# A low-rank adapter and a recurrence on one core: the prologue in another order from B2 on

### What does this kernel compute?

```python
# x: 4 x 512 x 256; cond: 4 x 256; RANK = 8
c = layernorm(cond) * gamma + beta
w = gelu(c @ W1 + bias1) @ W2 + bias2                 # W2: 256 x 8192
a1, b1, a2, b2 = [t.reshape(B, D, R) for t in split(w, 4)]
u   = einsum('btd,bdr->btr', x, a2)
mid = gelu(einsum('btd,dl->btl', x, base_down) + einsum('btr,blr->btl', u, b2))
v   = einsum('blr,btl->btr', b1, mid)
x2  = x + x + einsum('btl,kl->btk', mid, base_up) + einsum('bkr,btr->btk', a1, v)
# recurrence over the 512 time steps
h   = tanh(x2[:, t] @ Wx + b + h @ Wh)                # 512 times
out = x2 + h
```

### What was edited?

In the prologue the filler products (`keep_busy`) are fewer, B2's second product stands ahead of u, and A1's second product is cut into its two halves, each behind its own load; the products of step 0 are split in two parts around A1's. The two products with b2d and a1d in the prologue become four 32x32 products each, straight from the factors; b2d and a1d are made in steps 3 to 7 of the recurrence. The queue waits for A1's last two loads before it loads x's other rows. In the last tile the products that bring x2's last rows are cut into halves of 64 columns and stand in steps 3 to 6.

```diff
-        EARLY_SUMS, X2_LAST, EARLY_TURN, EARLY_ROWS = TS - LAST + 1, 9, 11, 12
+        EARLY_SUMS, X2_LAST, EARLY_TURN, EARLY_ROWS = TS - LAST + 1, 3, 11, 12
...
             load_w2(A1)
+            sp.wait_ge(ld_w2[A1][1][0], 16)
+            sp.wait_ge(ld_w2[A1][1][1], 16)
             sp.dma_start(xb_sb[:].rearrange("p r d -> p (r d)"),
...
@@ VectorE
-            keep_rank(B2, 0)
-            spread(b2d, B2, 0).then_inc(b2d_ready, 1)
+            for c in range(2):
+                keep_rank(B2, c)
             dve.wait_ge(u_psum, 1)
             nc.vector.tensor_tensor(u0_sb[:], ...).then_inc(u_ready, 1)
-            keep_rank(B2, 1)
-            spread(b2d, B2, 1).then_inc(b2d_ready, 1)
             residue(0, 0)
-            keep_rank(B1, 0)
-            keep_rank(B1, 1)
+            for c in range(2):
+                keep_rank(B1, c)
             dve.wait_ge(b1T_psum, 2)
             nc.vector.tensor_copy(b1T[:, 1], turned(1)).then_inc(b1T_ready, 1)
+            keep_rank(A1, 0)
             dve.wait_ge(v0_psum, 1)
             nc.vector.tensor_tensor(v0_sb[:], ...).then_inc(v0_ready, 1)
-            for n in range(K2):
-                keep_rank(A1, n)
-                spread(a1d, A1, n).then_inc(a1d_ready, 1)
-                dve.wait_ge(up_psum, n + 1)
-                make_x2(n, 0, TS).then_inc(x2_first, 1)
+            dve.wait_ge(up_psum, 1)
+            make_x2(0, 0, TS).then_inc(x2_first, 1)
+            keep_rank(A1, 1)
+            dve.wait_ge(up_psum, 2)
+            make_x2(1, 0, TS).then_inc(x2_first, 1)
...
+            PLACING = {3: (a1d, A1, 0, a1d_ready), 5: (a1d, A1, 1, a1d_ready), 6: (b2d, B2, 0, b2d_ready),
+                       7: (b2d, B2, 1, b2d_ready)}
+            def place(dst, j, c, done):
+                spread(dst, j, c).then_inc(done, 1)
...
+                    if tile == 0 and i in PLACING:
+                        place(*PLACING[i])
@@ TensorE
+            def w_half_products(j, c, k):
+                pe.wait_ge(ld_w2[j][c][k], 16)
+                for e in range(NCH):
+                    last = nc.tensor.matmul(wbank(j, c)[Q * e:Q * (e + 1), :], gRep[:, k].rearrange("p b r -> p (b r)"),
+                                            w2_sb[:, k, j, HC * (NCH * c + e):HC * (NCH * c + e + 1)], start=False,
+                                            stop=(k == K2 - 1), skip_group_check=True)
+                if k == K2 - 1:
+                    last.then_inc(w_ready[j], 1)
...
+            def strip_products(j, n, rhs, ncol, done):
+                for e in range(NCH):
+                    rows = slice(Q * e, Q * (e + 1))
+                    last = nc.tensor.matmul(columns(bank[4 + n][rows, 0:ncol]), fac[j][rows, n], rhs[rows], start=False,
+                                            stop=True, skip_group_check=True)
+                last.then_inc(done, 1)
+
             def a1_first_product(n):
-                nc.tensor.matmul(columns(bank[4 + n][:, 0:B * BL]), a1d[:, P * n:P * (n + 1)], v0_sb[:], start=False,
-                                 stop=True, skip_group_check=True).then_inc(up_psum, 1)
+                pe.wait_ge(fac_ready[A1], n + 1)
+                strip_products(A1, n, v0_sb, B * BL, up_psum)
...
             bias_product(B2, 1)
-            keep_busy(4, 7)
             w_products(B2, 0)
             pe.wait_ge(fac_ready[A2], 2)
             turn_factor(A2, a2T_psum)
-            for c in range(2):
-                bias_product(B1, c)
+            bias_product(B1, 0)
+            w_products(B2, 1)
             pe.wait_ge(a2T_ready, 2)
...
             last.then_inc(u_psum, 1)
-            w_products(B2, 1)
...
+            bias_product(B1, 1)
             pe.wait_ge(u_ready, 1)
             for m in range(K2):
-                pe.wait_ge(b2d_ready, m + 1)
-                nc.tensor.matmul(columns(bank[4 + m][:, 0:B * T0]), b2d[:, P * m:P * (m + 1)], u0_sb[:], ...)
-                keep_busy(4, 6)
+                pe.wait_ge(fac_ready[B2], m + 1)
+                strip_products(B2, m, u0_sb, B * T0, mid_psum)
             w_products(B1, 0)
-            for c in range(2):
-                bias_product(A1, c)
+            bias_product(A1, 0)
...
             w_products(B1, 1)
-            keep_busy(7, 7)
+            bias_product(A1, 1)
+            keep_busy(3, 6)
...
-            def x2_last_rows(k):
-                nc.tensor.matmul(last_rows(k), x2T[:, k, (T - LAST) * B:T * B], ident[:], start=True, stop=False, ...)
+            def x2_last_rows(k, h):
+                cols = slice(P // 2 * h, P // 2 * (h + 1))
+                nc.tensor.matmul(last_rows(k)[:, cols], x2T[:, k, (T - LAST) * B:T * B], ident[:, cols], start=(h == 0),
+                                 stop=False, skip_group_check=True)
...
-            state_products(0, 0)
+            high_products(0, 0)
+            w_products(A1, 0)
             pe.wait_ge(b1T_ready, 2)
             for k in range(K2):
                 v0_product(k)
-            w_products(A1, 0)
-            keep_busy(6, 7)
+            w_half_products(A1, 1, 0)
             pe.wait_ge(v0_ready, 1)
-            pe.wait_ge(a1d_ready, 1)
             a1_first_product(0)
-            w_products(A1, 1)
+            w_half_products(A1, 1, 1)
+            rest_products(0, 0)
             pe.wait_ge(ld_wx, 16)
             pe.wait_ge(x2_first, 1)
             for m in range(K2):
                 first_input_product(0, m, 0)
-            bias_start(0, 1, 0)
-            first_input_product(1, 0, 0)
-            keep_busy(8, 7)
-            pe.wait_ge(a1d_ready, 2)
             a1_first_product(1)
-            bias_start(0, 1, 1)
-            first_input_product(1, 1, 0)
-            keep_busy(3, 7)
+            for m in range(K2):
+                bias_start(0, 1, m)
+                first_input_product(1, m, 0)
             pe.wait_ge(x2_first, K2)
             over_pairs(recurrence)
```

More of the change, by code:

```diff
@@ L717, in base_down_product @@
                                  start=(k == 0), stop=False, skip_group_check=True)
+            def w_half_products(j, c, k):
[6 more added lines that the diff above has]
+                    last.then_inc(w_ready[j], 1)
             def w_products(j, c):
                 for k in range(K2):
[L721 to L727, removed]
+                    w_half_products(j, c, k)
             def turn_factor(j, done):
@@ L804, in _ @@
             last.then_inc(upT_psum, 1)
+            bias_product(B1, 1)
             pe.wait_ge(u_ready, 1)
             for m in range(K2):
-                pe.wait_ge(b2d_ready, m + 1)
-                nc.tensor.matmul(columns(bank[4 + m][:, 0:B * T0]), b2d[:, P * m:P * (m + 1)], u0_sb[:], start=False,
-                                 stop=True, skip_group_check=True).then_inc(mid_psum, 1)
-                keep_busy(4, 6)
+                pe.wait_ge(fac_ready[B2], m + 1)
+                strip_products(B2, m, u0_sb, B * T0, mid_psum)
             w_products(B1, 0)
-            for c in range(2):
-                bias_product(A1, c)
+            bias_product(A1, 0)
             pe.wait_ge(upT_ready, 1)
@@ L859, in early_transpose @@
                                     ident[:]).then_inc(yT_ready, 1)
-            def x2_last_rows(k):
-                nc.tensor.matmul(last_rows(k), x2T[:, k, (T - LAST) * B:T * B], ident[:], start=True, stop=False,
-                                 skip_group_check=True)
+            def x2_last_rows(k, h):
+                cols = slice(P // 2 * h, P // 2 * (h + 1))
+                nc.tensor.matmul(last_rows(k)[:, cols], x2T[:, k, (T - LAST) * B:T * B], ident[:, cols], start=(h == 0),
+                                 stop=False, skip_group_check=True)
             def state_last_rows(k):
@@ L889, in fill_product @@
                         pe.wait_ge(fu_ready, blk - 1)
+                    if c == 0 and blk == 2:
+                        pe.wait_ge(b2d_ready, K2)
                     nc.tensor.matmul(columns(fill_out(tile, 1 + c)), b2d[:, P * c:P * (c + 1)], u_sb[:], start=False,
@@ L908, in fill_product @@
                         pe.wait_ge(fv_ready, blk)
+                    if c == 0 and blk == 1:
+                        pe.wait_ge(a1d_ready, K2)
                     nc.tensor.matmul(columns(fill_out(tile, 1 + c)), a1d[:, P * c:P * (c + 1)], v_sb[:], start=False,
@@ L928, in turn_rows, with state_product, high_products, rest_products @@
                 last.then_inc(rows_psum, 1)
-            def state_products(pair, s):
+            def state_product(pair, s, part, k, m, rhs, stop=False):
                 p, q = s // TS, s % 2
                 col0 = B * (s % TS // 2)
+                n = B if stop else W
+                return nc.tensor.matmul(zbank(p, q, m)[:, col0:col0 + n], whp[part][:, k, P * m:P * (m + 1)],
+                                        rhs[:, 0:n], start=False, stop=stop, skip_group_check=True)
+            def high_products(pair, s):
+                for k in range(K2):
```

(27 more changed lines are left out.)

### What did one profiled run look like?

The page is one execution under the profiler, slowest core; times in us unless marked ns, Lnnn a source line. Parts: engine busy times, 40 slices in busy tenths (PEclk is TensorE's granted clock), DMA queues, the critical chain, the costliest instruction groups (busy, mean ns, idle before and its releaser), DMA issues.

```text
span 523.1 us, 33150 instructions
## 1 busy us (share of the span) xinstructions
PE 505.3 (97%) x14760; PEld 471.2 (90%) x14760; DVE 290.7 (56%) x2274; ACT 175.5 (34%) x1159; POOL 22.0 (4%) x35
## 2 busy tenths in 40 slices
PE   9999999999999999999999999999999999998987
PEld 6569999999999999999999999999999999997885
DVE  2545565565556556555655555565655655565554
ACT  3103333333333333333333333333333333333322
POOL 7350000000000000000000000000000000000000
PEclk9999999999999999999999999999999999999999
DMA  8970000000000000000000000000000000000000
GB/s 295 398 217 4 4 14 4 5 14 4 14 5 14 4 9 11 4 14 4 15 4 14 4 5 14 5 14 4 14 4 4 14 4 14 4 14 4 5 14 13
DMA packets 8026, 16.05 MB, mean 31 GB/s; under 512 B 540, under 2 KB 5708, under 8 KB 7884
## 3 DMA queue, kind: packets, MB, share of 16 engines
q1 hardware_dynamic: 7816, 13.90, 7.8%
q10 hardware_dynamic: 68, 0.05, 0.0%
HBM read 11.85 MB, written 2.10 MB: 27 GB/s over the span
## 4 chain that ended last, share of the span: by engine, by line
PE 95%; ACT 3%; issue 1%; DVE 1%; POOL 0%; DVEq 0%; POOLq 0%
PE bank L938 64%; PE bank L842 7%; PE bank L904 4%; PE bank L885 4%; ACT h_ring L494 3%; PE bank L909 2%; PE bank L899 2%; PE bank L880 2%; PE bank L890 2%; PE bank L689 2%; PE bank L723 2%; PE bank L851 1%; PE bank L702 1%; PE bank L826 1%; PE bank L926 1%
## 5 line engine op out<-in xcount | busy, mean ns | idle before, releaser
L938 PE MATMUL bank<-h_ring,whp 128*128 128x52 bf16 x6132 | 243.6, 186 | 12.7 <-ACT h_ring L494 12.7
L579 DVE TENSOR_TENSOR r_ring<-h_ring 128x4 f32<-128x4 f32 x1022 | 136.0, 163 | 206.1 <-ACT h_ring L494 203.6
L494 ACT ACTIVATE h_ring<-bank 128x4 f32<-128x4 f32 x1022 | 141.9, 174 | 318.9 <-PE bank L938 311.1
L938 PEld LDWEIGHTS bank<-h_ring,whp 128*128 128x128 bf16 x6132 | 188.3, 96 | 34.7 <-ACT h_ring L494 25.7
L938 PE MATMUL bank<-r_ring,whp 128*128 128x52 bf16 x4096 | 219.5, 185 | 0.0
L938 PEld LDWEIGHTS bank<-r_ring,whp 128*128 128x128 bf16 x4096 | 173.6, 96 | 0.0
L938 PE MATMUL bank<-l_ring,whp 128*128 128x52 bf16 (+1 forms) x2048 | 156.4, 178 | 0.0
L583 DVE TENSOR_TENSOR l_ring<-r_ring 128x4 bf16<-128x4 f32 x1024 | 135.7, 162 | 0.0
L938 PEld LDWEIGHTS bank<-l_ring,whp 128*128 128x128 bf16 x2048 | 121.5, 96 | 0.0
L842 PE MATMUL bank<-xp,wxp 128*128 128x32 bf16 x1488 | 63.0, 176 | 0.0
L842 PEld LDWEIGHTS bank<-xp,wxp 128*128 128x128 bf16 x1488 | 50.5, 95 | 0.0
(11 more groups left out here) (134 smaller groups left out, 241.7 us busy)
## 6 DMA issues: line engine op xcount, KB each, us to landing
w_sb<-in_L_cond_W SPq DMA_DIRECT2D x16, 512.0 KB, 11.5
out<-o_sb SPq DMA_DIRECT2D x15, 128.0 KB
x_sb<-in_x SPq DMA_DIRECT2D x3, 512.0 KB, 15.6
x_sb<-in_x SPq DMA_DIRECT2D x1, 256.0 KB, 3.9
w_sb<-in_L_cond_W SPq DMA_DIRECT2D x1, 256.0 KB, 3.8
down_sb<-in_L_cond_base_down SPq DMA_DIRECT2D x1, 256.0 KB, 5.2
wh_sb<-in_L_cond_Wh SPq DMA_DIRECT2D x1, 256.0 KB, 11.4
up_sb<-in_L_cond_base_up SPq DMA_DIRECT2D x1, 256.0 KB, 11.6
```

Of the source, the lines that this page charges most:

```text
L494: nc.scalar.activation(state, zt, ACT.Tanh).then_inc(h_ready, 1)
L579: nc.vector.tensor_tensor(r_ring[:, k, q, 0:B], state_before(pair, s, k)[:, 0:B], state_hi_before(pair, s, k)[:, 0:B], ALU.subtract).then_ ...
L938: return nc.tensor.matmul(zbank(p, q, m)[:, col0:col0 + n], whp[part][:, k, P * m:P * (m + 1)], rhs[:, 0:n], start=False, stop=stop, skip_ ...
```

### What were the times without the change?

| | |
|---|---|
| time, median of three runs | 525.01 us |
| the profiled execution's own time | 524.89 us |
| its span | 523.1 us |
| TensorE products (PE) | 505.3 us busy, 97% |
| VectorE (DVE) | 290.7 us busy, 56% |
| ScalarE (ACT) | 175.5 us busy, 34% |
| granted TensorE clock | 1.0 in the mean |
| chain that ended last | PE 95%, ACT 3%, DVE 1%, issue 1% |
| products of the steps (L938) in that chain | 64% of the span |

### What happened to the run time?

Change in run time: -0.42%.

| | before | after |
|---|---|---|
| time, median | 524.52 us (8 runs, 523.93 to 525.34) | 522.50 us (8 runs, 521.04 to 523.20) |
| ratio of the times | | 0.9958, 95% interval 0.9944 to 0.9972 |
| the profiled execution's own time | 524.89 us | 522.22 us |
| its span | 523.1 us | 520.4 us |
| first tanh of the recurrence starts at | 37.44 us | 34.31 us |

What follows compares the result with a forecast made beforehand. The recurrence's start was taken as the bound, delayed by work ahead of A1's last products, not by loads. First tanh at 33.9 gains 3.5 us, 4.4 with x held back; expected 521.1 us, range 519.9 to 523.0.

Steps and rivals of the forecast that it cites:

- The loads are not the bound before: Before the recurrence: A1's last load lands about 31.1 us, but its last sixteen products begin only at 33.65, 2.5 later.
- The term for holding x back: Loads before the recurrence: A1 no longer shares DMA engines, so its last load could land 0.9 us earlier, gain 4.4.
- The spreads in steps 3 to 7: Recurrence steps 3 to 7: spreads land in VectorE's gaps of about 0.4 us and may cost 0.1 to 0.3 in all.
- The tail: At the end: moving the products for x2's last rows is worth 0.1 us either way.
- The rival, the clock: Before A1 lands: TensorE idles without filler, its clock falls, some 4 us more, 525.8 us; slower was given 0.03.

Runs made afterwards that it cites:

- A1's part alone: Kernel before plus A1's second half products behind their own loads, split step 0, 32x32 products, a1d in steps 3 and 5, fillers there out: 523.41 us, 0.9973.
- the part from B2 to B1 alone: Kernel before plus fillers out there, B2's second product ahead of u, 32x32 blocks, b2d in steps 6 and 7, three fillers behind B1: 522.58 us, 0.9963.

### Why the kernel became faster by 2.0 us, where 3.9 was forecast

The main cause of the gain is the order of the work on TensorE and VectorE ahead of the recurrence. Before the change the last products with A1's weights stood at 33.65 us behind filler, the spreading of B2 and A1 and the chain of A1's first half, 2.5 us after their weights had landed; after it they begin at 31.34, when the load is there, and the first tanh comes at 34.31 in place of 37.44 us. That part of the forecast was right. Both halves of the reordering carry it. With A1's part alone put into the kernel before, the first tanh came at 35.49 and the kernel took 0.9973 of before; with the part from B2 to B1 alone, 35.06 and 0.9963. The two gains at the start, 1.95 and 2.38 us, don't add up: both parts without the queue's wait bring 3.1.

A part of what the spreading cost lies in a collision. Before the change the spreading of B2's second half took 0.79 us, where others take 0.29, while GpSimd split Wh (21.19 to 22.35), and the product with b2d waited for it:

```profile
21.19 1.16 POOL L391 TENSOR_TENSOR wres<-wres,whp 128x512 f32<-128x512 f32 x1
...
21.70 0.79 DVE L566 TENSOR_TENSOR b2d<-fac,qmask 128x128 f32<-128x128 f32 x1
...
22.55 0.70 PE L808 MATMUL bank<-u_sb,b2d 128*128 128x256 f32 x2 [0.37 <-DVE b2d L566]
```

After the change that spreading stands in step 7 and takes 0.28 us. No run takes it out alone, so its share of the 2.38 us isn't shown.

**"The loads are not the bound before" was right, and so was that they would be after.** The forecast put the end of A1's last products at 31.6 from a landing at 31.1, and the first tanh at 33.9. Measured: the load landed at 31.30, the products ended at 31.98 and the tanh came at 34.31, 3.13 us earlier for 3.5. The missing 0.4 us is in part the later landing and in part the products, which took 0.64 us and not 0.5; from their end to the tanh it was 2.33 us, as forecast (2.3). B1's second products moved to 24.93, within the 24 to 25 that the forecast wanted. With Wx loaded behind A1 and x not held back, A1 landed at 30.1, its last products waited for no load, and the tanh came at 33.95, 0.39 us earlier than with x not held back alone. So the landing did bound the start, and the chain of A1's first half over VectorE allowed only 0.4 us more.

**The term for holding x back was wrong, in size and in sign.** The forecast gave it up to 0.9 us more (a gain of 4.4) and said that x's rows are "first wanted some 4 us into the recurrence", as if that were late enough. No gain is shown: A1's last load landed at 31.30 with the wait and at 31.33 without it, and from issue to landing it took 13.7 and 13.9 us in the two kernels traced with a wait, 13.7 to 14.8 us in the five without one that load in the same order. The cost is shown. xb (x's rows 64 to 127) was issued at 31.38 and landed at 38.81; step 4 wanted it just before. Steps 4 and 5 took 1.22 and 1.33 us in place of 0.94, a loss of 0.67 us. With the wait taken out both were back and the ratio was 0.9942 in place of 0.9958; with xb alone put ahead of the wait both were back too (0.94 and 0.98), ratio 0.9945. The intervals of these ratios overlap, so the loss is read from the steps and not from the times. The failed step is that the forecast placed x's landing by when it is wanted and not by how long a load takes from its issue.

**The spreads in steps 3 to 7 cost nothing**, where 0.1 to 0.3 us was forecast: without the queue's wait steps 4 and 5 took 0.95 and 0.94 us with the spreads in them, as before. VectorE's gaps of 0.4 us hold them.

**The tail gained 0.17 us**, where 0.1 either way was forecast: two steps of 1.03 and 1.02 us became 0.94. The products for x2's last rows took 0.41 us at 128 columns and 0.30 at 64. The two kernels with one part of the reordering each kept the old tail, and both have its two steps of 1.03 us.

**The rival, the clock, didn't come, but it was real.** The forecast feared that without filler TensorE's granted clock would fall, at a cost of some 4 us. It stayed at 1.00 in the profiled execution after the change, and at 0.999 or 1.000 in the mean of all eight; TensorE was busy 1.82 us of the 2 from 28 to 30 and 1.65 of the 2 from 30 to 32. In the kernel before with only its filler taken out, TensorE was busy 0.93 us of the 2 from 26 to 28 and 0.58 of the 2 from 30 to 32, and at 34 us the clock fell to 0.5 for 7 us. In that execution the recurrence started 1.29 us earlier and its first three steps took 2.3 us more. Four of that kernel's ten executions were like this one, 525.92 to 527.52 us at a mean clock of 0.992 to 0.997; the other six took 523.15 to 524.71. The change removes nearly all that filler and moves real products up into the places, but it isn't shown to be free of the fall: of twelve executions of the changed kernel with xb loaded ahead of the wait one took 525.49 us at a mean clock of 0.993. The Trainium skill, in "TensorE: Matmul & The Clock Gate", section "Part 1: The HAM clock gate (the "warmup" mystery)", says that the array runs at 1.2 or 2.4 GHz by how busy it has lately been; the trace agrees, with 0.5 and 1.00 as the only lasting levels.

The sum: 3.13 - 0.67 + 0.17 = 2.63 us between the profiled executions, against 3.9 forecast. Of the 1.27 us between them, 0.77 is the start, for which 3.9 counted on something between 3.5 and 4.4; 0.67 is the late steps, less the 0.17 of the tail. The medians differ by 2.0 us (1.5 to 2.9 by the interval of the ratio), as the profiled execution lies 0.37 us above the median before and 0.28 below it after. The measured 522.50 us lies in the forecast's range (519.9 to 523.0), near its slow end: the range was wide enough for a term that had the wrong sign. What sets the scatter of the eight runs after (521.04 to 523.20 us) wasn't traced; without the queue's wait five runs lay within 0.7 us.

### What carries over to other kernels?

When work moves up to meet a load, look next at every load that was moved behind it: its time is the moment of issue plus the whole of what a load takes there, and that has to be set against the first step that reads it. Hold back only the loads that are wanted late. Filler products may go where real products take their place; taken out alone, they cost the gain in four of ten executions through the clock. One profiled execution doesn't show such a fall or its absence: look at the granted clock of every run.

### What did the runs show of the hardware?

- The last bytes of a load come late, few at a time. After the change the DMA engines moved 14 GB/s from 30 to 32 us, at a share of 0.04. From 30.1 to 30.83 us eight packets ran, then none, and A1's last load landed at 31.30, about 0.5 us behind them. The stretches of 2 us, with the DMA share and GB/s last:

```profile
28.00:30.00 2.00, 1.82 (x27) 1.00 (x23) 0.86 (x3) 0.00 (x0) 1.86 (x3) 1.00 0.49 193
30.00:32.00 2.00, 1.65 (x27) 0.56 (x28) 0.69 (x3) 0.00 (x0) 2.00 (x2) 1.00 0.04 14
32.00:34.00 2.00, 1.86 (x31) 1.55 (x32) 1.30 (x5) 0.00 (x0) 2.00 (x1) 1.00 0.23 50
34.00:36.00 2.00, 2.00 (x37) 1.96 (x36) 0.82 (x7) 0.76 (x6) 0.28 (x1) 1.00 1.04 284
```

- A load can be held up by loads issued behind it. xb (256 KB) was issued at 31.38 onto engines that moved nothing, and landed 7.43 us later. Three loads of 512 KB followed it on the same queue. xb's rows move in packets of 2 KB, those of the three loads in packets of 1 KB: from 31.5 to 39.5 us, 128 packets are of 2 KB and up, which is the whole of xb, and 1289 are smaller. By 34.5 us only 39 of the 128 had moved, among 164 smaller ones, and the last of them ran shortly before 38. So the four loads shared the engines from the start. Why they did isn't shown; no run issues xb alone there.

```profile
DMA packets 1418, 1.56 MB, mean 195 GB/s; under 512 B 35, under 2 KB 1289, under 8 KB 1417
```

- TensorE's clock fell to half although its idle times in that stretch were short: the longest that the timeline shows in the kernel without filler is 1.42 us, ahead of A1's first product. It stayed at half through 4 us of busy steps, from 36 to 40. It fell in four of ten executions of one and the same kernel.
- A VectorE operation on 128x4 elements can take a GpSimd operation's whole length: with Wx loaded behind A1, a pair of subtractions took 1.21 us for 0.39 while GpSimd split Wx, and gave back the 0.4 us that the earlier start had brought.
